# Attention and feed-forward block: exp(q) transposed by DMA, other PSUM banks for kf and q, bo added by VectorE

**Trace summary.** One profiled execution on the slowest core, in us unless ns is written; L12 is line 12 of the kernel. 1 busy time (PEld: TensorE's weight loads), 2 busy tenths in 40 slices (PEclk: granted clock), 3 DMA queues, 4 the chain that ended last, 5 costly groups with the idle time before them and its releaser, 6 DMA issues.

```text
span 963.3 us, 14276 instructions; the slowest of 8 cores (961.7 to 963.3 us)
## 1 busy us (share of the span) xinstructions
PE 904.5 (94%) x4672; PEld 438.2 (45%) x4672; DVE 581.0 (60%) x972; ACT 407.2 (42%) x857; POOL 138.1 (14%) x126
## 2 busy tenths in 40 slices
PE   5699999999998998899989999998998998999995
PEld 1244444444444544455445444444544544544442
DVE  0366660566664255767487478568748748766754
ACT  0334443444445206454534625525434452536442
POOL 5010010010000704000040122104104004000000
PEclk9799999999999999999999999999999999999998
DMA  9979997599505423000610530340180070002022
GB/s 130 150 106 161 122 152 121 80 139 146 63 14 151 77 79 44 1 1 1 167 53 1 129 91 1 52 168 1 12 208 1 1 188 32 1 1 88 1 88 88
DMA packets 39880, 74.86 MB, mean 78 GB/s; under 512 B 3840, under 2 KB 20224, under 8 KB 39808
## 3 DMA queue, kind: packets, MB, share of 16 engines
q0 software_dynamic: 28368, 39.85, 30.4%
q1 hardware_dynamic: 11440, 34.09, 10.7%
HBM read 97.00 MB, written 16.78 MB: 118 GB/s over the span
## 4 chain that ended last, share of the span: by engine, by line
PE 86%; DVE 4%; issue 4%; DMA 2%; ACT 2%; POOL 1%; ACTq 0%; DVEq 0%; POOLq 0%
PE pd L379 11%; PE pd L458 11%; PE pd L533 11%; PE pd L504 11%; PE pd L554 10%; PE pd L351 10%; PE pd L567 10%; PE pd L519 3%; PE pd L430 3%; PE pd L394 3%; DMA wk_sb<-wk 2%; PE pd L362 1%; PE pd L476 1%; DVE xw L894 1%; DVE xk L907 1%
## 5 line engine op out<-in xcount | busy, mean ns | idle before, releaser
L379 PE MATMUL pd<-xn,kn 128*128 128x512 bf16 x512 | 122.1, 383 | 4.2 <-ACT kn L637 4.2
L554 PE MATMUL pd<-wr_sb,xr 128*128 128x512 bf16 x512 | 123.7, 385 | 0.0
L567 PE MATMUL pd<-wv_sb,ka 128*128 128x512 bf16 x512 | 120.9, 379 | 0.0
L458 PE MATMUL pd<-wq_sb,xq 128*128 128x512 bf16 x512 | 114.4, 379 | 1.0 <-DVE xw L868 1.0
L533 PE MATMUL pd<-xk,wk_sb 128*128 128x512 bf16 x512 | 112.8, 379 | 1.8 <-DVE xk L907 1.8
L504 PE MATMUL pd<-m_sb,qT 128*128 128x512 bf16 x512 | 112.8, 379 | 1.3 <-DVE m_sb L845 1.3
L351 PE MATMUL pd<-xt,wk_sb 128*128 128x512 bf16 x448 | 105.7, 379 | 0.0
L736 ACT ACTIVATE th<-pd 128x512 f32<-128x512 f32 x64 | 38.5, 601 | 133.5 <-PE pd L554 132.1
L818 DVE SCALAR_TENSOR_TENSOR g_acc<-g_acc,al,pd 128x512 f32<-128x512 f32 x112 | 83.5, 747 | 14.8 <-PE pd L379 1.7
L295 POOL TENSOR_TENSOR xw<-xw,bo_b 128x1024 f32<-128x1024 f32 x32 | 78.7, 2489 | 69.7 <-DMA xw<-x 53.2
L801 DVE TENSOR_REDUCE nmt<-pd 128x1 f32<-128x512 f32 x56 | 38.7, 692 | 80.3 <-PE pd L351 80.3
(11 more groups left out here) (82 smaller groups left out, 1044.1 us busy)
## 6 DMA issues: line engine op xcount, KB each, us to landing
xw<-x SPq DMA_DIRECT2D x32, 512.0 KB, 6.6
out<-xw SPq DMA_DIRECT2D x32, 512.0 KB, 3.6
xn<-x POOLq DMA_DIRECT2D x8, 1024.0 KB, 12.2
xq<-xT POOLq DMA_DIRECT2D x8, 1024.0 KB, 12.2
xt<-xT POOLq DMA_DIRECT2D x7, 1024.0 KB, 21.4
wk_sb<-wk POOLq DMA_DIRECT2D x8, 256.0 KB, 14.2
wavT_sb<-wavT POOLq DMA_DIRECT2D x1, 2048.0 KB, 23.1
wo_sb<-wo POOLq DMA_DIRECT2D x1, 2048.0 KB, 35.0
```

The costliest lines, as they stand in the source:

```text
L379: m = e.matmul(bank(4 + 2 * (s % 2) + h), kn[s % 2][:, t * 128:(t + 1) * 128], xn[w % 2][:, t * D + 512 * h:t * D + 512 * (h + 1)], start= ...
L458: m = e.matmul(bank(b + h), xq[:, i * T + 128 * t:i * T + 128 * (t + 1)], wq[:, i * D + 512 * h:i * D + 512 * (h + 1)], start=(i == 0), st ...
L554: m = e.matmul(bank(4 + j % 2), xr[w % 2][:, k * T + 128 * t:k * T + 128 * (t + 1)], wr[:, k * D + 512 * h:k * D + 512 * (h + 1)], start=( ...
L567: m = e.matmul(bank(6 + j % 2), ka[:, k * T + 128 * t:k * T + 128 * (t + 1)], wv2[:, k * D + 512 * h:k * D + 512 * (h + 1)], start=(k == 0 ...
```

**Starting point.**

| | before |
|---|---|
| median of 3 runs | 967.57 us (967.47 to 969.48) |
| profiled execution, its own time | 964.93 us |
| span of the profiled execution, slowest core | 963.3 us |
| cores | 961.7 to 963.3 us, granted clock 0.987 to 0.989 |
| PE busy | 904.5 us (94%) |
| DVE busy | 581.0 us (60%) |
| ACT busy | 407.2 us (42%) |
| POOL busy | 138.1 us (14%) |

**Computes.**

```python
x = L0_attn_x                                    # [8, 4096, 1024] float32
# attention, for each batch element
q = softmax(x @ Wq, axis=-1)                     # over the 1024 features
k = softmax(x @ Wk, axis=-2)                     # over the 4096 tokens
v = x @ Wv
ctx = (k.T @ v) * 0.125
x = layernorm(x + ((q @ ctx) / 1024) @ Wo + bo)
# feed-forward
x_prev = x shifted by one token (zeros first)
xr = mu_r * x + (1 - mu_r) * x_prev
xk = mu_k * x + (1 - mu_k) * x_prev
r = sigmoid(xr @ W_r.T)
out = r * (square(relu(xk @ W_k.T)) @ W_v.T)
x = layernorm(x + out)
```

**Modification.** Exp(q) goes to one of four SBUF buffers qn, one for each tile of a window, and is transposed from there into qT by a DMA that ScalarE issues; the 32 times 8 transposes on TensorE and the 32 copies by ScalarE are gone. The product q takes the PSUM pairs 2, 4, 6 and again 2 for its four tiles (before: 2 and 4 in turn), and kf takes the banks 0, 1, 6 and 7 (before: 0 and 1). The additions of bo move from GpSimd to VectorE: between the squares of kf for windows 2 to 6, beside the evictions of M for window 0, between the maxima of q for window 1, and ahead of the squares for window 7. The transposes of G and the product M change banks and places in the order; their edits are left out below.

```diff
@@ -82,7 +82,7 @@
     qT = bf("qT", 152, 8 * T)
     hr = [f32(f"hr{i}", 160 + 4.125 * i, T + 1) for i in range(2)]
     hk = [f32(f"hk{i}", 162.0625 + 4.125 * i, T + 1) for i in range(2)]
-    qn = [bf(f"qn{i}", 177 + 2 * i, D) for i in range(2)]
+    qn = [bf(f"qn{i}", [177, 179, 197, 199][i], D) for i in range(4)]
     th = [f32(f"th{i}", 181 + 2 * i, T) for i in range(4)]
     ka = bf("ka", 189, 8 * T)
 
...
@@ -186,6 +187,13 @@
     def h_from(w):
 
         return 0 if w == NW - 2 else 2
+
+    def q_pair(t):
+
+        return [2, 4, 6, 2][t]
+
+    def kf_bank(m):
+        return [0, 1, 6, 7][m % 4]
 
     def k_bank(s):
         return s if s < 8 else s % 2
...
@@ -288,12 +296,6 @@
                         in_=xT_h.rearrange("(c p) n -> p c n", p=128)[:, :, T * w:T * (w + 1)]
                         ).then_inc(l_xq, 16)
 
-        def add_bo(w):
-            e.wait_ge(l_xw[w % 3], 64 * (w // 3 + 1))
-            for t in range(NT):
-                xs = xw[w % 3][:, t * D:(t + 1) * D]
-                e.tensor_tensor(xs, xs, bo_b[:], ALU.add).then_inc(bod, 1)
-
         def rstd1(w):
             e.wait_ge(vv1, w + 1)
             e.tensor_tensor(rs1[:], ve1[:], mhalf[:], ALU.pow).then_inc(pw1, 1)
...
@@ -308,20 +310,13 @@
                             ALU.mult).then_inc(pw2, 1)
 
         load_xq(0)
-        e.wait_ge(lsm, 48)
-        add_bo(0)
         load_xq(1)
-        add_bo(1)
         rstd1(0)
         load_xq(2)
-        add_bo(2)
         rstd1(1)
         for w in range(NW):
             if 1 <= w < NW - 1:
                 rstd1(w + 1)
-                if w + 2 < NW:
-                    e.wait_ge(hap, NT * (w + 2))
-                    add_bo(w + 2)
             rstd2(w, 0)
             if w + 3 < NW:
                 load_xq(w + 3)
...
@@ -450,54 +442,35 @@
                     e.wait_ge(mev, 8)
                 else:
                     e.wait_ge(thv, 8 * (w - 1))
+            elif t == 2:
+                if w == 0:
+                    e.wait_ge(gac, 2 * NS)
+                elif w == 1:
+                    e.wait_ge(qex, 3)
+                else:
+                    e.wait_ge(zt, 8 * (w - 1))
             else:
-                e.wait_ge(qex, n - 1)
-            b = 2 + 2 * (t % 2)
+                e.wait_ge(qex, NT * w + 1)
             for i in range(8):
                 for h in range(2):
-                    m = e.matmul(bank(b + h), xq[:, i * T + 128 * t:i * T + 128 * (t + 1)],
+                    m = e.matmul(bank(q_pair(t) + h), xq[:, i * T + 128 * t:i * T + 128 * (t + 1)],
                                  wq[:, i * D + 512 * h:i * D + 512 * (h + 1)],
                                  start=(i == 0), stop=(i == 7))
             m.then_inc(qmm, 1)
 
-        def q_transpose(w, t):
-            n = NT * w + t
-            e.wait_ge(qex, n + 1)
-            if t >= 2:
-                e.wait_ge(qev, n - 1)
-            elif w == 0:
-                e.wait_ge(gac, 2 * NS)
-            elif w == 1:
+        def q_window(w):
+            for t in range(NT):
+                q_tile(w, t)
+
+        def u_tile(w, j):
+            t, h = j // 2, j % 2
+            if h == 0:
+                e.wait_ge(qtr[t], 16 * (w + 1))
+            if j < 2 and w == 0:
                 e.wait_ge(mea, 8)
                 e.wait_ge(mev, 8)
-            else:
-                e.wait_ge(zt, 8 * (w - 1) - 1 + t)
-            for c in range(8):
-                m = e.transpose(bank_bf(6 + t % 2)[:, c * 128:(c + 1) * 128],
-                                qn[t % 2][:, c * 128:(c + 1) * 128], id_b[:])
-            m.then_inc(qtm, 1)
-
-        def q_window(w):
-            q_tile(w, 0)
-            q_tile(w, 1)
-            q_transpose(w, 0)
-            q_tile(w, 2)
-            q_transpose(w, 1)
-            q_tile(w, 3)
-            q_transpose(w, 2)
-
-        def u_tile(w, j):
-            t, h = j // 2, j % 2
-            if w == 0 and j == 0:
-                e.wait_ge(mea, 8)
-                e.wait_ge(mev, 8)
-            if h == 0:
-                e.wait_ge(qev, NT * w + t + 1)
-            if j < 2 and w == 0:
-                e.wait_ge(gta, 4)
-                e.wait_ge(gtv, 4)
             elif j < 2:
-                e.wait_ge(qex, NT * w + 3)
+                e.wait_ge(qex, NT * w + 4)
             else:
                 e.wait_ge(uev, 8 * w + j - 1)
             for d in range(8):
...
@@ -512,32 +485,35 @@
             if c >= 2:
                 e.wait_ge(mixc, 8 * w + c - 1)
             elif w == 0:
-                e.wait_ge(kex, NS)
+                e.wait_ge(gta, 4)
+                e.wait_ge(gtv, 4)
             else:
-                e.wait_ge(kfr, 8 * w - 1 + c)
+                e.wait_ge(kfr, 8 * w - 3 + c)
             for t in range(NT):
                 m = e.transpose(bank(c % 2)[:, t * 128:(t + 1) * 128],
                                 xw[w % 3][:, t * D + 128 * c:t * D + 128 * (c + 1)], id_f[:])
             m.then_inc(htm, 1)
 
-        def kf_window(w, q_left):
+        def kf_window(w):
             e.wait_ge(mixc, 8 * (w + 1))
             if w == 0:
                 e.wait_ge(l_wkf, 16)
             for m in range(8):
                 if m < 2:
-                    e.wait_ge(mixc, 8 * w + 7 + m)
+                    pass
+                elif m < 4:
+                    e.wait_ge(qex, NT * min(w + 1, NW - 1) + 3)
+                    if w == NW - 1:
+                        e.wait_ge(zt, 8 * w - 2 + m - 1)
                 else:
-                    e.wait_ge(kfr, 8 * w + m - 1)
+                    e.wait_ge(kfr, 8 * w + m - 3)
                 for k in range(8):
-                    i = e.matmul(bank(m % 2), wk2[:, k * D + 128 * m:k * D + 128 * (m + 1)],
+                    i = e.matmul(bank(kf_bank(m)), wk2[:, k * D + 128 * m:k * D + 128 * (m + 1)],
                                  xk[:, k * T:(k + 1) * T], start=(k == 0), stop=(k == 7))
                 i.then_inc(kfm, 1)
-                if m == 1 and q_left is not None:
-                    q_transpose(q_left, 3)
-                    if q_left == NW - 1:
-                        for j in range(8):
-                            u_tile(q_left, j)
+                if m == 1 and w == NW - 2:
+                    for j in range(8):
+                        u_tile(w + 1, j)
 
         def c_tile(w, j):
             t, h = j // 2, j % 2
...
@@ -560,9 +536,7 @@
             if j >= 2:
                 e.wait_ge(zt, 8 * w + j - 1)
             else:
-                e.wait_ge(qev, NT * min(w + 2, NW))
-                if w == NW - 1:
-                    e.wait_ge(zt, 8 * w - 1 + j)
+                e.wait_ge(kfr, 8 * w + 7 + j)
             for k in range(8):
                 m = e.matmul(bank(6 + j % 2), ka[:, k * T + 128 * t:k * T + 128 * (t + 1)],
                              wv2[:, k * D + 512 * h:k * D + 512 * (h + 1)],
...
@@ -584,26 +558,27 @@
                 k_transpose(s - 1)
             if s >= 10:
                 g_step(s - 2)
-        q_window(0)
+        q_tile(0, 0)
+        q_tile(0, 1)
         g_transpose(0)
+        q_tile(0, 2)
+        g_transpose(1)
+        q_tile(0, 3)
         for c in range(8):
-            if c < 7:
+            if 1 <= c < 7:
                 g_transpose(c + 1)
-            if c == 0:
-                q_transpose(0, 3)
             m_product(c)
         for j in range(8):
             u_tile(0, j)
         q_window(1)
         h_transpose(0, 0)
         h_transpose(0, 1)
-        q_transpose(1, 3)
         for j in range(8):
             u_tile(1, j)
             if j < 6:
                 h_transpose(0, 2 + j)
         for w in range(NW):
-            kf_window(w, w + 1 if 1 <= w < NW - 1 else None)
+            kf_window(w)
             if 1 <= w < NW - 2:
                 for j in range(8):
                     u_tile(w + 1, j)
...
@@ -666,28 +641,20 @@
             e.wait_ge(qmx, n + 1)
             if t == 0 and w >= 2:
                 e.wait_ge(rqs, w - 1)
-            if n >= 2:
-                e.wait_ge(qtm, n - 1)
-            e.activation(qn[t % 2][:], pair(2 + 2 * (t % 2)), ACT.Exp, bias=nmx[w % 2][:, t:t + 1],
-                         scale=1.0, accum_out=qs[w % 2][:, t:t + 1]).then_inc(qex, 1)
-
-        def q_evict(w, t):
-            n = NT * w + t
-            e.wait_ge(qtm, n + 1)
             if t == 0 and w >= 1:
                 e.wait_ge(umm, 8 * w)
-            e.activation(qT[:].rearrange("p (c n) -> p c n", c=8)[:, :, 128 * t:128 * (t + 1)],
-                         bank_bf(6 + t % 2).rearrange("p (c n) -> p c n", c=8), ACT.Copy, bias=0.0,
-                         scale=1.0).then_inc(qev, 1)
+            if w:
+                e.wait_ge(qtr[t], 16 * w)
+            e.activation(qn[t][:], pair(q_pair(t)), ACT.Exp, bias=nmx[w % 2][:, t:t + 1],
+                         scale=1.0, accum_out=qs[w % 2][:, t:t + 1]).then_inc(qex, 1)
+            e.wait_ge(qex, n + 1)
+            e.dma_start_transpose(
```

(65 more changed lines are left out.)

**Estimate beforehand.** TensorE was taken to bound the kernel: 967.6 us, minus 22.7 us taken from TensorE, plus 13 us for bo on VectorE, gave 958 us, taken as 956 because additions might be shorter without GpSimd; range 944 to 980 us.

**After the run.** Faster: a run takes 1.6% less time than it did.

| | before | after |
|---|---|---|
| median | 968.53 us (4 runs, 967.47 to 969.96) | 952.46 us (4 runs, 952.25 to 955.01) |
| ratio | | 0.9839, 95% interval 0.9816 to 0.9862 |
| profiled execution, its own time | 964.93 us | 952.35 us |
| span, slowest core | 963.3 us | 950.8 us |
| PE / DVE / ACT / POOL busy | 904.5 / 581.0 / 407.2 / 138.1 us | 886.7 / 596.3 / 377.6 / 59.0 us |

The kernel is 16 us faster. Some 87 matmul records are missing in the trace after (4329 against 4416 weight loads), so its PE busy time is a little low.

What follows compares the result with a forecast made beforehand.

Steps and rivals of the forecast that it cites:

- VectorE pays 2.0 us for each addition, 13 us lost in all: Adding bo on VectorE: 32 additions at 2.0 us each, costing about 13 us over steady windows, window 1 and the last.
- a loss of 4 us: Window 1: three additions of bo delay the maxima of q and then the mixes, about 4 us.
- forecast 4 us: Last window: all four additions of bo stand ahead of the squares and the u evictions, about 4 us.
- 22.7 us leave TensorE: TensorE: removing 256 transposes of exp(q), 19.5 us busy, and 3.2 us of waits for exp saves up to 22.7 us.
- The prediction's rival for a slower end: DMA transposes of some 10 us, one after another, delay u products; near 1038 us; slower overall given 0.23.
- the copies leave ScalarE, which has room: ScalarE: it no longer copies the transposed tiles of exp(q) and has room; no size given.
- the four banks of kf and the third pair of q buy little: PSUM banks: little gain, since steady waits show only transposes of h held by VectorE, 7.7 us in three windows.

**Why the prediction came out right, and which of its steps did not.**

The forecast was 956 us in a range of 944 to 980, and faster; measured were 952.46 us against 968.53 us. The direction and the time held, but through errors that cancelled: the work taken from TensorE was counted at 22.7 us and is worth 0.7 us once bo is moved, and the move of bo was counted as a loss of 13 us and is a gain of 14.1 us. That the sum came near was luck.

**Main cause.** What made the kernel faster is that GpSimd no longer adds bo. With that part alone the kernel took 953.18 us against 967.27 us, 14.1 us less; with the transposes by DMA and the new banks, and GpSimd still adding, it took 962.15 us, 5.1 us less. GpSimd's additions had held up a VectorE operation with two inputs in SBUF, to 2.40, 2.06 and 1.73 us instead of 0.69 us, three times in each of five windows, two of them just ahead of the mixes, and TensorE then waited 2.57 us for the mixes in each of these windows. With bo moved alone its waits for the mixes fell from 17.1 to 4.3 us. The prediction read the 1014 ns mean of that operation as the normal price of two float32 operands in SBUF. It was a mean of 49 operations at 0.69 us and 15 of 1.73 to 2.40 us; the minimum and median of the line, or a timeline with both engines, would have told so.

**The step "VectorE pays 2.0 us for each addition, 13 us lost in all" failed, size and sign.** One takes 1.22 us. With the square of 0.42 us beside it, it fits into the 1.73 us that TensorE takes for a block of kf (16 matmuls take 3.62 us), and in the steady windows TensorE waits for neither. For window 1 a loss of 4 us was forecast: with bo moved alone, windows 0 to 2 took 132.4 us against 132.5 us, with the same 4.3 us of waits for the mixes. Ahead of the last window the four additions cost one wait, 1.8 us with bo moved alone and 2.7 us in the changed kernel (forecast 4 us). The term is not +13 us but, measured alone, -14.1 us.

**The step "22.7 us leave TensorE" was too large and was mostly spent again.** Busy time counts the end of each group as modelled, 0.61 us for eight transposes; from the first transpose to the next matmul the timeline before shows 0.45 us:

```profile
459.20 0.61 PE L476 MATMUL pd<-id_b,qn 128*128 128x128 bf16 x8
459.65 0.59 PE L533 MATMUL pd<-xk,wk_sb 128*128 128x512 bf16 x2
```

That is 32 x 0.45 = 14.4 us, not 19.5 us. The 3.2 us of waits for exp were replaced by a wait of 2.1 us for exp in window 1. Added to the kernel with bo moved, the whole rest of the change is worth only 953.2 - 952.5 = 0.7 us, which is within the noise of both: the four steady windows gain 7.5 us (299.7 to 292.2, near 16 x 0.45 us) and the way from the start to the first u products loses 7.2 us (345.9 to 353.1).

**Where it went.** The issue of the third DMA transpose held ScalarE for 13.6 us, after SyncE had issued eight loads of x of 512 KB, and TensorE idled 10.7 us and then ran at a granted clock of 0.63 to 0.69 for a time. With those loads issued after the transposes of window 0 the kernel took 941.64 us and no issue took over 2.5 us on any core. The prediction's rival for a slower end had DMA transposes that take 10 us each, a time that no row gave, one after the other, and hold up the u products. In the changed kernel (durations of the issues in ns, then the us to landing, each as minimum, median and maximum):

```profile
L651 ACTq DMA_TRANSPOSE qT<-qn x32: 1247/1249/13617, 298.7 to 838.5; - x32
...
DMA to landing us min/median/max: 3.0/3.5/21.4
```

The median to landing was 3.5 us, and no u product waited for one. The harm came from the issuing side, and there the step "the copies leave ScalarE, which has room" failed: each copy of 1.02 us was replaced by an issue that holds ScalarE for 1.25 us as a rule, and for 13.6 us once. The prediction put the issue at nothing. How the loads of x made the issue wait is open: moving them ended it, and the load of xq is ruled out, since with GpSimd still adding bo xq was loaded after an issue of 11.35 us. The Trainium skill, "DMA: Bandwidth & Descriptors", section "Issuing engines are not separate DMA queues", says that DMAs of the scalar, sync and gpsimd engines run on the same 16 DMA engines and interleave, and that the time to start one is usually small beside the DMA. The traces here cannot settle the first point: the profile gives a mean busy share of 1.05 for the 16 engines from 310 to 320 us, with the loads of x and of xq issued just before, which fits it. On the second this case is an exception: the start was the larger part, 13.6 us against a median of 3.5 us to landing.

**The step "the four banks of kf and the third pair of q buy little" failed for kf; the pair of q was not tested.** It was read from the waits of the kernel before, where a transpose stood on TensorE between the last q product and kf and another two blocks later, and ScalarE issued no DMA. With the transposes gone, kf starts at once while ScalarE does the last exp and the issue. With the loads of x held and kf back on two banks the kernel took 952.29 us instead of 941.64 us, with waits of 1.6 to 2.6 us for the relu in five windows. Its four steady windows took 300.2 us, no less than the 299.7 us of the kernel that had only bo moved, with two banks and the transposes on TensorE; with four banks they took 292.2 us. So here the four banks are the condition under which the DMA transposes pay.

**What to carry to other kernels.**

Look at the minimum, the median and the maximum of a costly operation, not only at its mean: two durations in one line can mean that something beside it holds it up, and moving a GpSimd operation off a moment when VectorE reads two SBUF inputs can be worth more than the work moved. A DMA transpose is not free when it is issued by an engine that also evicts PSUM: count its issue as that engine's time, give the products behind it enough banks, and keep bulk loads from being issued just ahead of it (941.64 against 952.46 us here). The cost of small matmuls is their spacing, not their busy time.

**What was not expected of the hardware.**

- A GpSimd addition of 128x1024 float32 (2489 ns on average) stretches a VectorE operation with two SBUF inputs from 0.69 to as much as 2.40 us, and leaves one with an input in PSUM at 0.67 us.
- VectorE adds 128x1024 float32 from two SBUF inputs in 1217 ns, half of GpSimd's time.
- The issue of one DMA transpose of 128x1024 bf16 takes ScalarE 1.25 us as a rule, 1.43 to 2.44 us some 2 us after the issue of a load of xq, and 10.3 to 13.6 us on the eight cores when eight loads of 512 KB had been issued by SyncE.
- The same wait of 2.57 us of TensorE has two prices, even in one trace. In the kernel before, three of five such waits passed at a granted clock of 1.00, and two came with stretches of 10 us at 0.88 and 0.95, and at 0.83. An idle time of 10.7 us came with stretches at 0.69 and 0.63.
